# A transformer pair on eight cores: the first attention's output projection moved into the attention, one block for the whole program

## The diff under test

- The three program parts run in one block; the semaphores of the first part are not cleared in between but reused by `layer1` from their last count (`Over`, `Since`), and small buffers are shared.
- The context is transposed by chunks of 128 channels (two turns of heads) as these are finished, split into `wkv_hi` and `wkv_lo`, and projected inside the attention's last steps; the last chunk follows after the attention.
- `ob` is loaded after the sixth turn, the first tile of `x` as soon as the last context matmul is done, and the other three tiles in a second transfer.
- In the opening the value weights are loaded ahead of the ternary ones, matmuls on a constant buffer are issued before and between the input's transposes, and the value bias is added to whole rows of `v0` instead of while the values are spread.

The diff, with the changed indentation and the renaming of waits left out:

```diff
 def sync(sp):                                    # heads_and_attention0
+            if t == 0:
+                sp.wait_ge(busy_done, 1)
             sp.wait_ge(out_lo, 2 * (t // 2 + 1) if t < SETS else 8)
...
         sp.dma_start(raw[1], w_v[:, :, D:2 * D]).then_inc(w_in[1], 16)
+        sp.dma_start(raw[2], w_v[:, :, 2 * D:3 * D]).then_inc(w_in[2], 16)
         sp.dma_start(gate, a["gateT"]).then_inc(tern_in, 16)
         sp.dma_start(up, a["upT"]).then_inc(tern_in, 16)
...
-        sp.dma_start(raw[2], w_v[:, :, 2 * D:3 * D]).then_inc(w_in[2], 16)
...
 def gpsimd(pool):
+        pool.wait_ge(bias_v_in, 16)
+        for t in range(NT):
+            pool.wait_ge(v_rows_ok, t + 1)
+            pool.tensor_tensor(v0[:, t, :], v0[:, t, :], v_bias[:, :], ALU.add).then_inc(v_biased, 1)
+        pool.wait_ge(v_biased, NT)
+        pool.wait_ge(totalled, 1)
         for i in (1, 2):
             pool.memset(vst[i], 0.0).then_inc(vst_cleared, 1)
...
-                shift = v_bias[:, t * G * HD0:(t + 1) * G * HD0].rearrange("p (h d) -> p h d", h=G)
-                pool.tensor_tensor(vst[t % VBUFS][:, :, :, 0:HD0], src, shift[:, None].to_broadcast([P, QT, G, HD0]),
-                                   ALU.add).then_inc(v_ok, 1)
+            pool.tensor_scalar(vst[t % VBUFS][:, :, :, 0:HD0], src, 1.0, 1.0, ALU.mult, ALU.mult).then_inc(v_ok, 1)
...
 def tensor(pe):
             def turn_maxima(t):
                 pe.wait_ge(msplit_ok, t + 1)
+            if t in (4, 6):
+                pe.wait_ge(chunk_lo_ok, t // 2 - 1)
...
             def turn_context(t):
                 pe.wait_ge(cT_ok, t + 1)
+            if t == 6:
+                pe.wait_ge(chunk_lo_ok, 3)
...
+        def keep_busy(times):
+            for _ in range(times):
+                mm = pe.matmul(bank[7], fresh[0][:, K_SIDE, 0:P], fresh[0][:, K_SIDE, :], start=True, stop=True)
+            return mm
+
+        def turn_chunk(c):
+            pe.wait_ge(normed, 2 * c + 2)
+            for q in range(QT):
+                mm = pe.transpose(bank[7][:, q * P:(q + 1) * P], ctx0[:, q, c * P:(c + 1) * P], ident[:, :])
+            mm.then_inc(bridge.c_turned, 1)
+
+        def project_out(t, chunks):
+            pe.wait_ge(chunk_lo_ok, max(chunks) + 1)
+            if 0 in chunks:
+                pe.wait_ge(ow_lo_ok, KC)
+                pe.wait_ge(exped, ALONE * G + (24 if t < 2 else 26))
+            toks = slice(t * P, (t + 1) * P)
+            mm = three(pe, bank[OUT_BANK[t]], [(wkv_hi[:, c, toks], wkv_lo[:, c, toks], ow_hi[:, c, :], ow_lo[:, c, :])
+                                               for c in chunks], start=(0 in chunks), stop=(KC - 1 in chunks))
+            if KC - 1 in chunks:
+                mm.then_inc(bridge.o_done, 1)
+
+        pe.wait_ge(ones_ok, 1)
+        keep_busy(10)
             pe.wait_ge(ident_ok, 1)
             for t in range(QT):
...
                 mm.then_inc(turned, 1)
+            if t == 1:
+                keep_busy(5)
+        keep_busy(7).then_inc(busy_done, 1)
             pe.wait_ge(xT_lo_ok, QT)
...
+            if n == BLOCKS + BEHIND - 1:
+                project_out(0, range(KC - 1))
+            elif n == BLOCKS + BEHIND:
+                project_out(1, range(KC - 1))
                 if weigh is not None and n >= BLOCKS:
                     context(weigh)
                 t = turn_after(n, C_TURN_LAG)
                 if t is not None:
                     turn_context(t)
+            if chunk_at(n) is not None:           # steps 18, 26 and 34
+                turn_chunk(chunk_at(n))
+        project_out(2, range(KC - 1))
             turn_context(T - 1)
+        project_out(3, range(1))
+        turn_chunk(KC - 1)
+        project_out(3, range(1, KC - 1))
+        for t in range(NT):
+            project_out(t, range(KC - 1, KC))
...
 def vector(dve):
+        def chunk_low(c):
+            dve.wait_ge(chunk_hi_ok, c + 1)
+            dve.tensor_tensor(wkv_lo[:, c, :], bank[7], wkv_hi[:, c, :].bitcast(F32), ALU.subtract).then_inc(chunk_lo_ok, 1)
...
+            if chunk_at(n - 1) is not None:
+                chunk_low(chunk_at(n - 1))
             normalise(T - 1)
+        chunk_low(KC - 1)
 def scalar(act):
+        def chunk_high(c):
+            act.wait_ge(bridge.c_turned, c + 1)
+            act.activation(wkv_hi[:, c, :], bank[7], ACT.Copy).then_inc(chunk_hi_ok, 1)
...
 def sync(sp):                                    # middle
-        sp.dma_start(ob[:, :], a["ob"].rearrange("(a n) -> a n", a=1).to_broadcast([P, D])).then_inc(x_in, 16)
-        sp.dma_start(x_res[:, :, :], a["x"].rearrange("(t p) h -> p t h", p=P)).then_inc(x_in, 16)
+        sp.wait_ge(bridge.weighted, 6 * NT)
+        sp.dma_start(ob[:, :], a["ob"].rearrange("(a n) -> a n", a=1).to_broadcast([P, D])).then_inc(ob_in, 16)
+        sp.wait_ge(bridge.weighted, 8 * NT)
+        sp.dma_start(x_res[:, 0:1, :], x_v[:, 0:1, :]).then_inc(x_in0, 16)
+        sp.dma_start(x_res[:, 1:NT, :], x_v[:, 1:NT, :]).then_inc(x_in1, 16)
         sp.dma_start(wkv_raw[:, :, :], a["WkvT"].rearrange("(c p) n -> p c n", p=P)).then_inc(wkv_in, 16)
...
 def tensor(pe):
         def before():
-            for t in range(NT):
-                turn(ctx0[:, t, :], bank[C_BANK + t], c_turned)
-            for t in range(NT - 1):
-                project(t)
             turn_x1(0)
-            project(NT - 1)
-            pe.wait_ge(y_ok, NT - 1)
+            pe.wait_ge(bridge.built, BUILDS)
...
 def vector(dve):
             dve.wait_ge(applied[0], t + 1)
+            if t < 2:
+                dve.wait_ge((x_in0, x_in1)[t], 16)
             dve.tensor_tensor(tile_of(x_res, t), tile_of(x_res, t), y[:, t, :], ALU.add).then_inc(x1_ok, 1)
...
-            for t in range(NT):
-                low(cT_hi_ok, t, cT_lo[:, t, :, :], cT_hi[:, t, :, :], quads(bank[C_BANK + t]), cT_lo_ok)
-            dve.wait_ge(x_in, 32)
+            dve.wait_ge(ob_in, 16)
             attention_out(0)
```

More of the change, by code:

```diff
@@ L92, with at @@
 OCT = octonion_table()
+OUT_BANK = (4, 5, 0, 1)
+@dataclass
+class Since:
+    sem: object
+    base: int
+    def at(self, n):
+        return self.sem, self.base + n
+@dataclass
+class Over:
+    x_normed: Since
+    x_turned: Since
+    x_high: Since
+    x_low: Since
+    stat: Since
+    aggr: Since
+    eps: Since
+    rstd: Since
+    weights_in: list
+    x_in: list
+    bias_in: Since
+    value_bias_in: Since
+    weights_high: Since
+    q_low: Since
+    k_low: Since
+    v_low: Since
+    bias_scaled: Since
+    projected: Since
+    out_high: Since
+    out_low: Since
+    values_done: Since
+    value_rows: Since
+    biased: Since
+    busy: Since
+    cleared: Since
+    ternary_in: Since
+    summed: Since
+    totalled: Since
+    means: Since
+    down_mean: Since
+    limits: Since
+    scales: Since
+    above: Since
+    minus: Since
+    zeroed: Since
+    ident: Since
 @dataclass
@@ L108 @@
     early_done: object
+    built: object
+    weighted: object
+    c_turned: object
+    o_done: object
 @dataclass
@@ L178, in program @@
         with ExitStack() as tmp:
[L179 to L182, removed]
+            y2, ob = rows
             tT_hi = sb(tmp, "tT_hi", [P, KC, P], F32R)
@@ new lines, in sync, with load, maxima @@
+    def sync(sp):
+        def load(t, heads=range(G)):
+            sp.wait_ge(ones_ok, FILLS[t])
+            if t == 0:
+                sp.wait_ge(busy_done, 1)
+            sp.wait_ge(out_lo, 2 * (t // 2 + 1) if t < SETS else 8)
+            if t == SETS:
+                sp.wait_ge(rescored, NB * G)
+            for h in heads:
+                load_head(sp, stack_of(t, h), qk, t * G + h, stack_in[t % SETS][h // 2])
+        def maxima(t):
+            sp.wait_ge(mrow_ok, t + 1)
+            for h in range(G):
+                rows = head_rows(h, SLOTS, SLOTS + 2)
+                sp.dma_start(stack_of(t, h)[rows, Q_SIDE, :].bitcast(F32), mrow[2 * h:2 * h + 2, :].bitcast(F32)
+                             ).then_inc(max_in, 16)
+        for of, loaded in zip(GROUPS, x_in):
+            sp.dma_start(x_in_rows[:, of, :], x_v[:, of, :]).then_inc(loaded, 16)
+        sp.dma_start(raw[0], w_v[:, :, 0:D]).then_inc(w_in[0], 16)
+        sp.dma_start(bias[:, :], a["qkvb_cols"]).then_inc(small_in, 16)
+        sp.dma_start(raw[1], w_v[:, :, D:2 * D]).then_inc(w_in[1], 16)
+        sp.dma_start(raw[2], w_v[:, :, 2 * D:3 * D]).then_inc(w_in[2], 16)
+        sp.dma_start(gate, a["gateT"]).then_inc(tern_in, 16)
+        sp.dma_start(up, a["upT"]).then_inc(tern_in, 16)
+        sp.dma_start(down_main, a["downT"]).then_inc(tern_in, 16)
+        sp.wait_ge(t_cleared, 3)
+        for n in range(2):
+            sp.dma_start(down_rem[n * DI:n * DI + REM], a["down_restT"][n]).then_inc(tern_in, 16)
+        sp.dma_start(v_bias[:, :], a["qkvb"][2 * D:3 * D].rearrange("(a n) -> a n", a=1)
+                     .to_broadcast([P, D])).then_inc(bias_v_in, 16)
+        sp.dma_start(signs[:, :, :], a["signs"]).then_inc(signs_in, 16)
```

(278 more changed lines are left out.)

1116 lines of the change are left out of this document (432 added, 684 removed).

## What the kernel has to compute

```python
x = L0_attn_x                                                   # (2, 512, 512)
x = x + layernorm(attention0(layernorm(x)))                     # 32 heads of 16, biases, output projection
x = x + layernorm(octonion_ffn(layernorm(x)))                   # ternary weights, silu(gate) * up, then down
x = x + layernorm(attention1(layernorm(x)))                     # 32 heads of 128, 8 latent key heads, causal
x = x + layernorm(lora_mixture(layernorm(x)))                   # base weights plus 8 routed experts

def attention0(x):
    qkv = x @ qkvw + qkvb
    q, k, v = heads(qkv)
    probs = softmax(q @ k.T / sqrt(16))
    ctx = (probs @ v).reshape(B, S, 512)
    return ctx @ ow + ob
```

## Baseline

| | us |
|---|---|
| median of 2 runs | 438.82 (437.37 to 440.27) |
| the profiled execution | 436.81 |
| its span on the slowest core (core 4) | 435.0 |
| span of the eight cores | 418.5 to 435.0 |

### Profiler output for the unedited kernel

How to read it: one execution, slowest core, us unless ns; L and a number is a source line. 1 busy time by engine, 2 the same in 40 slices (tenths; PEclk the granted TensorE clock), 3 DMA queues, 4 the chain that set the end, 5 groups by cost and what they waited for, 6 DMA issues and landing times.

```text
span 435.0 us, 5362 instructions; the slowest of 8 cores (418.5 to 435.0 us)
## 1 busy us (share of the span) xinstructions
PE 381.4 (88%) x1859; PEld 274.1 (63%) x1859; DVE 261.3 (60%) x477; ACT 211.9 (49%) x365; POOL 180.0 (41%) x256
## 2 busy tenths in 40 slices
PE   1789989999998969699999999998799999996653
PEld 1567643333333228488888889877688888876441
DVE  4548998888888413554948433535557676557232
ACT  2531246777777753214333131663667766766100
POOL 4370069744754100114325101080567666684400
PEclk9999998999999897788888888888788999998968
DMA  7945340434402007202000205422051355520000
GB/s 212 322 108 101 57 73 14 76 65 72 75 2 99 2 2 197 118 0 96 2 0 0 99 0 194 136 96 98 0 188 42 157 194 193 193 99 0 0 2 24
DMA packets 13738, 37.08 MB, mean 85 GB/s; under 512 B 3036, under 2 KB 3180, under 8 KB 11408
## 3 DMA queue, kind: packets, MB, share of 16 engines
q1 hardware_dynamic: 13424, 36.35, 28.0%
q10 hardware_dynamic: 288, 0.39, 0.4%
HBM read 30.05 MB, written 0.26 MB: 70 GB/s over the span
## 4 chain that ended last, share of the span: by engine, by line
PE 40%; DVE 9%; ACT 7%; issue 4%; DMA 2%; POOL 1%; POOLq 0%; SPq 0%
PE psum L222 17%; PE psum L1061 10%; PE psum L1075 6%; DMA x_res<-in_x 2%; ACT psum L1671 2%; DVE m_up L1740 2%; PE psum L1547 2%; DVE m_down L1740 2%; ACT qk L1637 2%; PE psum L1068 1%; PE psum L1556 1%; DVE psum L1755 1%; DVE l_negmax L1758 1%; PE psum L1027 1%; ACT m_gate L1677 1%
## 5 line engine op out<-in xcount | busy, mean ns | idle before, releaser
L746 DVE TENSOR_REDUCE negmax<-psum 128x2 f32<-128x1024 f32 x64 | 75.7, 1218 | 13.7 <-PE psum L544 12.9
L1464 POOL TENSOR_TENSOR spare<-ctx,spare 128x2048 fp32r<-128x2048 f32 x7 | 32.2, 4602 | 26.4 <-ACT spare L1665 26.4
L1464 POOL TENSOR_TENSOR qk<-ternary,qk 128x2048 fp32r<-128x2048 f32 x8 | 36.8, 4595 | 15.4 <-ACT qk L1637 15.3
L989 POOL TENSOR_TENSOR rstdC<-vepsC,neghalf 128x1 f32<-128x1 f32 x16 | 8.8, 552 | 81.9 <-DVE vepsC L1194 81.9
L853 ACT ACTIVATE x_res<-psum 128x512 f32<-128x512 f32 (+1 forms) x56 | 34.1, 663 | 13.6 <-PE psum L563 12.8
L853 ACT ACTIVATE wkv_raw<-psum 128x512 f32<-128x512 f32 (+1 forms) x58 | 33.8, 634 | 9.9 <-PE psum L563 9.8
L222 PE MATMUL psum<-spare,m_down 128*128 128x512 f32 x132 | 35.9, 426 | 1.7 <-DVE m_down L1740 1.7
L1740 DVE TENSOR_TENSOR m_up<-psum,m_gate 128x512 fp32r<-128x512 f32 (+1 forms) x32 | 18.7, 620 | 29.9 <-ACT m_gate L1677 20.5
L222 PEld LDWEIGHTS psum<-spare,m_down 128*128 128x128 f32 x132 | 26.6, 207 | 9.3 <-DVE m_down L1740 3.1
L1740 DVE TENSOR_TENSOR m_down<-psum,m_down 128x512 fp32r<-128x512 f32 (+1 forms) x24 | 16.5, 689 | 20.7 <-ACT m_down L1655 13.3
L1075 PE MATMUL psum<-m_down,qk 128*128 128x512 f32 x96 | 27.4, 441 | 0.0
(11 more groups left out here) (241 smaller groups left out, 963.4 us busy)
## 6 DMA issues: line engine op xcount, KB each, us to landing
ternary<-in_wq SPq DMA_DIRECT2D x7, 1024.0 KB, 8.1
ctx<-in_wo SPq DMA_DIRECT2D x7, 1024.0 KB, 6.0
m_up<-qk SPq DMA_DIRECT2D x30, 64.0 KB, 2.3
spare<-qk SPq DMA_DIRECT2D x24, 64.0 KB, 2.3
v<-in_x SPq DMA_DIRECT2D x2, 512.0 KB, 5.2
ctx<-in_qkvw SPq DMA_DIRECT2D x1, 1024.0 KB, 8.9
wkv_raw<-in_qkvw SPq DMA_DIRECT2D x1, 1024.0 KB, 12.7
x_res<-in_qkvw SPq DMA_DIRECT2D x1, 1024.0 KB, 17.9
```

The costliest lines, as they stand in the source:

```text
L746: dve.tensor_reduce(negmax[t % 2][:, q, 2 * pair:2 * pair + 2], psum[:, 2 * pair:2 * pair + 2, :], AX_X, ALU.max, negate=True).then_inc(ma ...
L989: pool.tensor_tensor(rstd[:, n, :], veps[:, n, :], neghalf[:, :], ALU.pow).then_inc(rstd_ok[n], 1)
L1464: pool.tensor_tensor(flat(lo), flat(raw), flat(hi).bitcast(F32), ALU.subtract).then_inc(sem, 1)
```

## A guess before measuring

The prediction took the kernel around the change to be bound by a chain, not throughput. It summed 438.8 - 6.6 - 2 + 2 = 432, lowered to 431 us for partly hidden chunks, with a range of 422 to 437 us.

## Measured

Faster: a run takes 2.8% less time than it did.

The kernel after takes 426.81 us (median of 11 runs) against 439.08 us of the kernel before on the same chip (10 runs). The ratio is 0.9718, with a 95% interval of 0.9683 to 0.9753: 2.8% faster. The comparisons leave out executions in which the cores of one die were disturbed, such as one of 457.0 us before and one of 450.4 us after. The profiled execution took 424.14 us; the span of its slowest core, core 4, is 422.3 us, 12.7 us less than before.

What follows compares the result with a forecast made beforehand.

Steps and rivals of the forecast that it cites:

- that of the clock: Granted clock, called the uncertain part: all cores might keep full clock, giving 418 to 424 us; chance one in six.
- a shorter gap between attention and feed-forward: The 22.5 us from the last normalised context (161.8 us) to the first gate matmul (184.3); shortening it might keep full clock.
- The sign that the prediction read: Core 2, with a mean clock of 0.966, ends 16.5 us before core 4 in the kernel before.
- The chain: From the last attention tile's normalisation to the first gate matmul: feed-forward starts at 177.5 us instead of 184.1.
- The boundary: Between first attention and feed-forward: projection mostly inside the attention's tail and input asked for earlier, 6.6 us gained.
- the opening: At the kernel's start: value weights loaded ahead of the ternary ones let value projection start earlier, about 2 us gained.
- transposing the context in chunks inside the attention: In the steady attention: two chunks turned, about 1 us each on VectorE and TensorE, 2 us lost, perhaps partly hidden.
- The longer way to the last normalised context: At the attention's end: projections between the last context matmuls delay the last normalisation by about 4.6 us, to 166.4.
- The steps from there to the first gate matmul: After the attention: transposes 0.7, split 1.3, matmuls 0.8, normalisation 6.2, transposes with split 2.1 us, from 166.4 to 177.5.
- The sum: Whole kernel: 438.8 - 6.6 - 2 + 2 = 432 us, set to 431 as the chunks may hide in part.

## Review

### Why the time was in the range, and which steps missed

**The main cause is the granted clock, not the shorter chain.** Before, six of eight cores were granted 0.81 of full clock from 171 to about 333 us, a level that set in during an unbroken row of 36 output-projection matmuls. From its first gate matmul of the feed-forward to its end each of these cores needed 250.8 to 253.1 us; cores 2 and 3, which stayed at 1.00 in the same execution, needed 239.7 and 243.4. The change spreads the projection over the attention's last steps, no core falls to 0.81 in its trace, and the part from the first gate matmul to the end takes 241.3 to 245.1 us. With the row of the kernel before only broken up by light transposes, and the feed-forward still starting at 184.15 us, no core falls in the trace either, and three of four executions took 423.6 to 429.1 us (the fourth, 458.7, had cores 4 to 7 at mean clocks of 0.79 to 0.87), against 426.8 for the whole change and 438.2 to 439.1 for the kernel before. That is the whole gain, as far as it can be resolved, without any of the change's shorter chain. The Trainium skill, page "TensorE: Matmul & The Clock Gate", Part 1, tells of a peak-current limiter that takes a whole die to 13/16 of its clock (1.95 GHz) while several of its cores run dense matmuls. The level agrees with the 0.81 of the trace. The rest does not: in the kernel before, cores 0 and 1 fell to it while cores 2 and 3 of the same die stayed at 1.00, and in the kernel after all eight cores run the same dense feed-forward at 1.00. Here the measurement decides. The feed-forward multiplies by ternary matrices and the projection does not; no run here tells whether that matters.

**The step that failed is that of the clock.** The prediction took the lower clock as the likeliest case to stay, kept it out of its sum, and gave one chance in six to its going, as a consequence of a shorter gap between attention and feed-forward. The gap is not what decides: the clock fell at 171 us, in the projection and ahead of the gap, and this stood in the trace before. In the kernel after TensorE of core 4 even idles longer ahead of the feed-forward's first tile (4.2 us, before 3.8), and there is no 0.81. The kernel with the broken row keeps the kernel before's chain, and its clock stays up. The sign that the prediction read, core 2 ending 16.5 us before core 4, was the clock in part only: 5.3 us of it are an earlier start of the feed-forward, 11.2 the faster rest.

**The chain was forecast to the right end on core 4, by terms that were partly off.** The first gate matmul was forecast for 177.5 us and came at 177.25, from 184.1; in the mean of the eight cores it comes 4.8 us earlier and not 6.9. The boundary was priced at 6.6 us gained, the opening at 2 gained, transposing the context in chunks inside the attention at 2 lost. The opening gave 1.8 us: the first scores start at 32.20 instead of 33.97 us. Of that lead 1.6 us are left at the last scores of the second pass (154.42 instead of 155.98), in the mean of the cores 0.9, so the chunks cost 0.2 to 0.9 us and not 2, with the effect of a few stretches at half clock in both kernels mixed in. The boundary then gave 5.3 us on core 4 (6.9 less 1.6). The longer way to the last normalised context was right: 5.0 us after allowing for the lead, forecast 4.6. The steps from there to the first gate matmul took 12.0 us, forecast 11.1.

**The sum let the whole chain gain through to the end, and at full clock it does not come through.** Beside the kernel with only the row broken up, the kernel after starts its feed-forward 6.9 us earlier on core 4 and ends 2.5 us earlier (422.3 and 424.8 us); in the mean of the cores it starts 4.2 us earlier and ends 1.1 us earlier. Its feed-forward takes about 2 us more on every core (68.3 to 69.0 against 66.6 to 66.7): on core 4 TensorE is idle for 4.2 us while the normalisation runs, its clock falls to 0.50, and the gate matmuls start at that pace, where the kernel before spent the slow stretch on its last projected tile. Another 2.6 us are lost behind it on core 4, in the mean 1.1; where is not shown. At the lower clock the chain may pay more: with the whole projection put behind the attention, two cores at mean clocks of 0.891 and 0.895 ended at 427.6 and 427.3 us, where the six such cores of the kernel before ended at 433.0 to 435.0. No run has the change itself at the lower clock.

**Reloading the input tile by tile gained nothing.** In one transfer of 1 MB it landed 5.3 us after its issue on core 4, well before the first residual add, and the kernel took 424.7 us. In the kernel before, the landing of 7.5 to 9.5 us came in part from the two weight loads behind it: held back, they left it at 6.7 to 9.2 us. The change also moves the broadcast load of the projection bias, issued just ahead of the input, into the attention, and it issues the input earlier; which of these took the rest is not shown.

**The opening is worth about what its trace shows.** With the value weights loaded late again and the constant-buffer matmuls removed, the first scores came 1.7 us later in the mean of the cores, and the clock stayed at 1.00 in the feed-forward. The kernel took 429.0 us, in runs of 425.5 to 429.8 that overlap with those of the whole change.

So the time of 426.8 us lies in the range of 422 to 437 us and 4 us below the forecast of 431: a chain that was sized nearly right on core 4 and paid out only in part, and a clock that was held for unlikely and paid most. To that extent the nearness is luck. The forecast held a change too small to tell for likeliest (0.55), and the kernel became 2.8% faster; for the case that came, a clock that stays up, it named 418 to 424 us.

### What to carry to other kernels

When some cores of a kernel run at a lower granted clock, look for the instant at which it falls, and at what TensorE does there, before pricing any chain: a long row of dense matmuls that neighbouring cores run at the same time can cost more in the stages behind it than in itself. Spread such a row over a stage of lighter work, or put light work between its groups, and compare the clock by core. Count a gain at the start of a stage only once you know that the stage starts at full clock.

### What the runs showed of the hardware that was not expected

- The lower level comes to pairs of cores. In each of the 45 executions with clocks on record, both cores of a pair (0 and 1, 2 and 3, 4 and 5, 6 and 7) have a mean clock below 0.91 or neither has. In the trace before, cores 0 and 1 fall at 171.1 and 171.3 us and rise at 333.3 and 333.6. One pair is enough to set the time: an execution of the kernel before in which only cores 2 and 3 were low (0.893 and 0.896) took 438.22 us. In the three traces with an unbroken row, the five pairs whose rows started within 1.3 us of each other fell, and the seven with 1.9 us or more between them did not.
- The lower level lasts far beyond the row in which it sets in: the row took about 9 us, and the level stayed for 160 us, through stages which other kernels here run at 1.00.
- In the kernel after, a run of 426.8 us had six cores at 417.6 to 420.5 us and two at 425, with a mean clock of 0.933. The trace of the kernel with its opening undone shows such a core: core 2 (mean clock 0.934, span 427.9 us), granted clock by stretch,

```profile
66.00:72.00 6.00, 6.00 (x28) 0.50 0.01 3
...
78.00:84.00 6.00, 6.00 (x24) 0.50 0.47 78
```

  is held at half clock (1.2 GHz) for some 24 us of the first attention, from 64 to 88 us, although TensorE is not idle, and starts its feed-forward at 186.4 us, where core 0 starts at 177.9. One or two cores with that mean clock go with six of the eleven runs after, which took 426.6 to 427.2 us; four of the other five took 423.5 to 424.8. What picks them is not shown.
